# A two-layer graph attention kernel: the first three blocks' neighbours split by source column and gathered in two parts

**Profiler page.** How to read it: one execution, slowest core, us unless ns; L and a number is a source line. 1 busy time by engine, 2 the same in 40 slices (tenths; PEclk the granted TensorE clock), 3 DMA queues, 4 the chain that set the end, 5 groups by cost and what they waited for, 6 DMA issues and landing times.

```text
span 393.5 us, 5227 instructions
## 1 busy us (share of the span) xinstructions
PE 344.1 (87%) x1656; PEld 213.8 (54%) x1656; DVE 322.2 (82%) x816; ACT 199.8 (51%) x449; POOL 186.6 (47%) x178
## 2 busy tenths in 40 slices
PE   0899899999999988999999934699989999999970
PEld 0444645555444644788888813456545655665540
DVE  2999999985978477777988687778899999999772
ACT  3975874466430224555654321122446776677780
POOL 7776558777771000000000047888778878770000
PEclk9999999999999999999999975899999999999995
DMA  6999464436994402921111237665675776662014
GB/s 250 373 384 378 177 214 121 185 126 160 229 231 92 145 0 66 383 106 66 57 55 57 82 110 209 177 171 161 172 191 164 201 215 209 182 205 82 27 56 142
DMA packets 34758, 65.10 MB, mean 165 GB/s; under 512 B 15649, under 2 KB 16801, under 8 KB 32673
## 3 DMA queue, kind: packets, MB, share of 16 engines
q1 hardware_dynamic: 25632, 42.45, 32.1%
q0 software_dynamic: 9088, 22.20, 20.5%
HBM read 53.50 MB, written 8.52 MB: 158 GB/s over the span
## 4 chain that ended last, share of the span: by engine, by line
PE 41%; DVE 26%; POOL 13%; issue 7%; ACT 6%; DMA 5%; SPq 0%; DVEq 0%; ACTq 0%; POOLq 0%
PE ps L639 17%; PE ps L841 15%; POOL adjT L607 9%; DVE adjT L2006 8%; POOL pr L530 5%; DMA arenaA<-in_x_dram 2%; DVE arenaC L1878 2%; DVE adjT L1876 2%; DVE ps L1936 2%; DVE arenaA L1942 2%; DVE ps L1929 2%; PE ps L621 2%; PE ps L830 2%; DVE arenaB L1845 2%; ACT adjT L1015 1%
## 5 line engine op out<-in xcount | busy, mean ns | idle before, releaser
L639 PE MATMUL ps<-arenaB,adjT 128*128 128x512 f16 x512 | 115.6, 379 | 2.7 <-ACT adjT L1015 1.6
L530 POOL DMA_INDIRECT pr<-in_adj_dram,aidx x79 | 82.0, 1038 | 30.6 <-issue 23.0
L607 POOL DMA_INDIRECT adjT<-seqtab,eidx x64 | 77.2, 1206 | 19.5 <-issue 19.5
L955 PE MATMUL ps<-adjT,arenaB 128*128 128x264 f32 x256 | 67.9, 412 | 18.5 <-DVE adjT L2006 14.1
L639 PEld LDWEIGHTS ps<-arenaB,adjT 128*128 128x128 f16 x512 | 48.8, 98 | 59.9 <-ACT adjT L1015 3.2
L607 POOL DMA_INDIRECT adjT<-seqtab,near x16 | 21.5, 1341 | 107.6 <-DMA seqtab<-arenaA 102.9
L955 PEld LDWEIGHTS ps<-adjT,arenaB 128*128 128x128 f32 x256 | 49.4, 200 | 41.1 <-DVE ps L1936 21.1
L841 PE MATMUL ps<-stage 128*128 128x272 f32 x256 | 61.5, 394 | 0.1
L868 PE MATMUL ps<-adjT 128*128 128x512 f32 x120 | 54.1, 593 | 1.0 <-ACT ps L1135 1.0
L841 PEld LDWEIGHTS ps<-stage 128*128 128x128 f32 x256 | 47.4, 190 | 9.5 <-ACT stage L1104 0.8
L2006 DVE TENSOR_TENSOR adjT<-adjT 128x1024 f32<-128x1024 f32 (+2 forms) x35 | 47.9, 1373 | 2.3 <-ACT adjT L1231 1.9
(11 more groups left out here) (277 smaller groups left out, 486.7 us busy)
## 6 DMA issues: line engine op xcount, KB each, us to landing
stage<-in_adj_dram SPq DMA_DIRECT2D x16, 1024.0 KB, 6.1
seqtab<-arenaA SPq DMA_DIRECT2D x16, 264.0 KB, 2.0
arenaA<-in_x_dram SPq DMA_DIRECT2D x4, 1024.0 KB, 12.0
out_dram<-arenaC SPq DMA_DIRECT2D x16, 256.0 KB, 3.5
arenaB<-in_x_dram SPq DMA_DIRECT2D x1, 1536.0 KB, 10.6
pr<-in_adj_dram,aidx POOLq DMA_INDIRECT x79
arenaC<-in_L_gnn_Wq_dram SPq DMA_DIRECT2D x1, 1024.0 KB, 16.6
arenaC<-in_L_gnn_Wk_dram SPq DMA_DIRECT2D x1, 1024.0 KB, 20.0
```

What stands on the lines that cost most here:

```text
L530: g.indirect_dma_start(out=avals[:, t:t + 1], out_offset=None, in_=adj_flat, in_offset=bass.IndirectOffsetOnAxis(ap=aidx[:, t:t + 1], axis ...
L607: g.indirect_dma_start(out=Grow[:, b % GR, k, :], out_offset=None, in_=seqtab, in_offset=bass.IndirectOffsetOnAxis(ap=source, axis=0)).the ...
L639: ins = t.matmul(bank(4 + b % 2), adjT[:, b, j, :], xsplit[:, w, j, :], start=(j == 0 and w == 0), stop=(j == NB - 1 and w == 1))
L955: ins = t.matmul(bank(2 * (b % 2) + c, HALF), ehot[:, b % HOTS, k - 1, :], Grow[:, b % GR, k, c * HALF:(c + 1) * HALF], start=False, stop= ...
```

**Timings so far.**

| | before |
|---|---|
| median of 3 runs (lowest, highest) | 396.0 us (394.48, 397.65) |
| profiled execution | 395.34 us |
| its span in the profile | 393.5 us |
| busy: PE, DVE, ACT, POOL | 344.1, 322.2, 199.8, 186.6 us |
| chain that ended last, by engine | PE 41%, DVE 26%, POOL 13%, issue 7%, ACT 6%, DMA 5% |
| L607, gathers from `seqtab` by `eidx`, x64 | 77.2 us, mean 1206 ns |
| L607, gathers by `near`, x16 | 21.5 us, mean 1341 ns |
| L475, stores to `seqtab`, x16 | 264 KB each, 2.0 us to landing |

**Reference program.**

```python
x = _layernorm(x + _L0_gnn_ref(x, adj, pairs, Wq, bq, Wk, bk))
x = _layernorm(x + _L1_gnn_ref(x, adj, W_seq, a1, a2, W_out, b_out))

def _L1_gnn_ref(x, adj, W_seq, a1, a2, W_out, b_out):
    seq = (x @ W_seq).reshape(N, H, DH)                    # N 2048, H 16, DH 32
    score1 = jnp.einsum('nhd,d->hn', seq, a1)
    score2 = jnp.einsum('nhd,d->hn', seq, a2)
    scores = leaky_relu(score1[:, :, None] + score2[:, None, :], 0.2)
    scores = scores + (1.0 - adj)[None, :, :] * MASK_VAL
    attn = jax.nn.softmax(scores, axis=-1)
    hidden = jnp.einsum('hij,jhd->ihd', attn, seq).reshape(N, D_IN)
    return jax.nn.elu(hidden @ W_out + b_out)
```

**Change tried.** For blocks 0 to 2 the lists hold, instead of the column, 2049 minus the column, so that each list begins with the lowest column. Their edges are split at column 1664 (the first 13 blocks of the table). The `near` slot and three of the packed slots take edges below it and are gathered as soon as 13 blocks are stored; the fourth packed slot takes the edges above it and is gathered when all 16 are. DVE and ACT work on these blocks in two parts, (0, 4) and (4, 5); before, only block 0 was in two parts, (0, 3) and (3, 5). Some small operations on DVE make the split counts and positions. There are four buffers of gathered rows, and the order of the first operations of the second layer on DVE and ACT is another. Without the renaming of buffers and semaphores:

```diff
-    GR = 3
-    KW = 18 + 32
-    FEW = 3
+    GR = 4
+    KW = 18 + 32 + 1
+    EARLY = 3
+    CUT = NB - 3
...
         def parts_of(b):
 
-            return ((0, FEW), (FEW, GE)) if b == 0 else ((0, GE),)
+            return ((0, KE), (KE, GE)) if b < EARLY else ((0, GE),)
+
+        def nth_part(b, lo):
+
+            return sum(len(parts_of(a)) for a in range(b)) + 1 + (lo > 0)
+
+        def table_stored(eng):
+            eng.wait_ge(tab_first, 16 * CUT)
+            eng.wait_ge(tab_store, 16 * (NB - CUT))
 
         def lots_of(b):
 
-            return tuple((k, k + 1) for k in range(GE)) if b == 0 else ((0, 2), (2, GE))
+            if b == 0:
+                return tuple((k, k + 1) for k in range(GE))
+            return ((0, 2), (2, KE), (KE, GE)) if b < EARLY else ((0, 2), (2, GE))
...
-                sp.dma_start(seqtab[b * P:(b + 1) * P, :], rows_of[:, b, :]).then_inc(tab_store, 16)
+                sp.dma_start(seqtab[b * P:(b + 1) * P, :], rows_of[:, b, :]).then_inc(tab_first if b < CUT else tab_store, 16)
...
             with pool.If(misfit < 1):
-                pool.wait_ge(tab_store, 16 * NB)
-                for b in range(NB):
+                def gather(b, k, landed, table=seqtab):
+                    source = near[:, b:b + 1] if k == 0 else eidx[:, b * KE + k - 1:b * KE + k]
+                    g.indirect_dma_start(out=Grow[:, b % GR, k, :], out_offset=None, in_=table,
+                                         in_offset=bass.IndirectOffsetOnAxis(ap=source, axis=0)
+                                         ).then_inc(landed, 16)
+
+                pool.wait_ge(edges_made, 1)
+                pool.wait_ge(tab_first, 16 * CUT)
+                for b in range(EARLY):
+                    for k in range(KE):
+                        gather(b, k, e_low[b], seqtab[0:CUT * P, :])
+                pool.wait_ge(tab_store, 16 * (NB - CUT))
+                for b in range(EARLY):
+                    gather(b, KE, e_high[b])
+                for b in range(EARLY, NB):
                     if b % 4 == 0:
                         pool.wait_ge(edges_made, b // 4 + 1)
                     if b >= GR:
                         pool.wait_ge(e_agg, b - GR + 1)
                     for k in range(GE):
-                        landed = e_first[k // FEW] if b == 0 else e_gather[b % GR]
-                        source = near[:, b:b + 1] if k == 0 else eidx[:, b * KE + k - 1:b * KE + k]
-                        g.indirect_dma_start(out=Grow[:, b % GR, k, :], out_offset=None, in_=seqtab,
-                                             in_offset=bass.IndirectOffsetOnAxis(ap=source, axis=0)
-                                             ).then_inc(landed, 16)
+                        gather(b, k, e_gather[b % GR])
...
             def count_rows():
                 pe.wait_ge(cnt_made, 1)
-                t.matmul(ps[:, 3, 0:NB], below[:], mv[:, :, 0], start=True, stop=True)
-                t.matmul(ps[:, 3, NB:2 * NB], ones[:], mv[:, :, 0], start=True, stop=True)
+                n = NB + EARLY
+                t.matmul(ps[:, 3, 0:n], below[:], counts[:, 0, :], start=True, stop=True)
+                t.matmul(ps[:, 3, n:2 * n], ones[:], counts[:, 1, :], start=True, stop=True)
...
                     for b in range(NB):
                         for lo, hi in parts_of(b):
-                            n = b + 1 + (b > 0 or lo > 0)
+                            n = nth_part(b, lo)
                             a0, a2 = (earg[:, i, lo * H1:hi * H1] for i in (0, 2))
                             act.wait_ge(e_arg, n)
                             if n >= 2:
@@ -1229,6 +1252,9 @@
                             s.activation(a2, a0, ACT.Relu, scale=-1.0).then_inc(e_cap, 1)
                             act.wait_ge(e_cap, n)
                             s.activation(G[:, b % GR, lo * H1:hi * H1, D1], a2, ACT.Exp, scale=-1.0).then_inc(e_exp, 1)
+                            if n == 1:
+                                act.wait_ge(self_made, 1)
+                                s.activation(sa[:, 2], sa[:, 1], ACT.Exp).then_inc(self_exp, 1)
...
+                found, rest = top[:, 0], top[:, 1]
+                if b < EARLY:
+                    link(v.tensor_scalar(top[:, 1], top[:, 0], -1.0, N + 1.0, ALU.mult, ALU.add))
+                    link(v.scalar_tensor_tensor(top[:, 1], top[:, 0], 0.0, top[:, 1], ALU.is_gt, ALU.mult))
+                    found, rest = top[:, 1], top[:, 0]
+                link(v.max(ek[:, b, 0:8], found))
+                link(v.match_replace(rest, ek[:, b, 0:8], found, 0.0))
+                v.max(ek[:, b, 8:16], rest)
...
+            def split_lists():
+
+                rank, some = ek[:, 0:EARLY, 0:16], top[:, 0, 0:EARLY * 16].rearrange("p (b k) -> p b k", b=EARLY)
+                v.memset(ek[:, :, KW - 1:KW], 0.0)
+                link(v.tensor_scalar(some, rank, (NB - CUT) * P + 0.5, None, ALU.is_gt))
+                link(v.tensor_reduce(fromlow[:, 0, :], some, X, ALU.add))
+                link(v.tensor_scalar(counts[:, 0, 0:EARLY], fromlow[:, 0, :], -1.0, 0.0, ALU.add, ALU.max))
+                v.tensor_scalar_add(counts[:, 1, 0:EARLY], counts[:, 0, 0:EARLY], 1.0)
+                dve.wait_ge(row_cast, EARLY)
+                dve.wait_ge(row_listed, EARLY)
+                link(v.tensor_tensor(fromlow[:, 1, :], deg[:, 0, 0:EARLY], deg[:, 1, 0:EARLY], ALU.subtract))
+                link(v.tensor_tensor(counts[:, 0, NB:NB + EARLY], fromlow[:, 1, :], fromlow[:, 0, :], ALU.subtract))
+                v.tensor_scalar_add(counts[:, 1, NB:NB + EARLY], counts[:, 0, NB:NB + EARLY], KE - 1.0)
+                link(v.tensor_scalar(some, rank, -1.0, N + 1.0, ALU.mult, ALU.add))
+                link(v.scalar_tensor_tensor(rank, rank, 0.0, some, ALU.is_gt, ALU.mult))
+                link(v.tensor_scalar(fromlow[:, 1, :], ek[:, 0:EARLY, 0], 1.0, float(CUT * P), ALU.max, ALU.min))
+                v.tensor_scalar_add(near[:, 0:EARLY], fromlow[:, 1, :], -1.0)
+                v.tensor_scalar(lacks[:, 0:EARLY], fromlow[:, 0, :], 0.5, NONE, ALU.is_lt, ALU.mult)
...
             def judge():
 
-                v.tensor_tensor(eend[:, 1, :], eend[:, 0, :], mv[:, :, 0], ALU.add)
+                v.tensor_tensor(eend[:, 1, :], eend[:, 0, :], counts[:, 0, 0:NB], ALU.add)
                 v.tensor_scalar(bad[:, 0:1], bad[:, 0:1], 0.0, None, ALU.is_gt)
                 v.tensor_scalar(bad[:, 1:2], bad[:, 1:2], 16.0, None, ALU.is_gt)
                 link(v.tensor_scalar(bad[:, 2:3], bad[:, 2:3], float(KE * P), None, ALU.is_gt))
                 v.tensor_reduce(bad[:, 3:4], bad[:, 0:3], X, ALU.add).then_inc(bad_made, 1)
+                v.scalar_tensor_tensor(ek[:, 0:EARLY, KW - 1], hend[:, 0, :], 0.5, fromlow[:, 0, :], ALU.add, ALU.subtract)
+                link(v.tensor_tensor(hend[:, 1, :], hend[:, 0, :], counts[:, 0, NB:NB + EARLY], ALU.add))
...
+            split_lists()
             list_keys(NB - 1)
...
+                    n = KE * P
+                    if b < EARLY:
+                        n -= P
+                        v.tensor_scalar(span[:, b % 2, n:], iota[:, n:n + P], hend[:, 0, b:b + 1], hend[:, 1, b:b + 1],
+                                        ALU.max, ALU.min)
+                    link(v.tensor_scalar(span[:, b % 2, 0:n], iota[:, 0:n], eend[:, 0, b:b + 1], eend[:, 1, b:b + 1],
                                          ALU.max, ALU.min))
                     v.tensor_tensor(span[:, b % 2], span[:, b % 2], iota[:, 0:KE * P], ALU.is_equal).then_inc(span_made, 1)
...
+                        if c == 0:
+                            last = spot[:, 0].rearrange("p (q k) -> p q k", q=4)[:, 0:EARLY, KE - 1]
+                            starts = sp_.rearrange("p (q k) c -> p q k c", q=4)[:, 0:EARLY, KE - 1, KW - 1]
+                            link(v.scalar_tensor_tensor(last, rowid[:, KE - 1:KE].to_broadcast([P, EARLY]), 2.0, starts,
+                                                        ALU.add, ALU.subtract))
...
+                def self_rest():
+
+                    v.tensor_tensor(sa[:, 0], sa[:, 2], sa[:, 3], ALU.subtract).then_inc(self_arg, 1)
                     dve.wait_ge(self_arg, 5)
                     v.tensor_scalar_min(sa[:, 1], sa[:, 0], 0.0).then_inc(self_made, 1)
+
+                def self_parts():
+
+                    dve.wait_ge(self_exp, 1)
+                    v.tensor_tensor(selfp, sa[:, 2], deg[:, 1, :].unsqueeze(2).to_broadcast([P, NB, H1]),
+                                    ALU.mult).then_inc(self_kept, 1)
...
                 def sparse():
                     sp_args[0] = 0
                     dve.wait_ge(edges_made, NB // 4 - 1)
+                    dve.wait_ge(seq_made, 2 * NB)
+                    dve.wait_ge(x_evac, NB)
                     self_args()
                     largest(0)
-                    dve.wait_ge(self_exp, 1)
-                    v.tensor_tensor(selfp, sa[:, 2], deg[:, 1, :].unsqueeze(2).to_broadcast([P, NB, H1]),
```

(87 more changed lines are left out.)

5 lines of the change are left out of this document (removed).

**Outcome.** New time over old: 0.9881, so faster.

| | before | changed |
|---|---|---|
| median (lowest, highest) | 395.69 us (394.48, 397.65) | 391.09 us (390.72, 391.31) |
| ratio, 95% interval | | 0.9881 (0.9854 to 0.9908) |
| profiled execution | 395.34 us | 390.72 us |
| its span in the profile | 393.5 us | 388.9 us |

A forecast was written before the change was run, and what follows sets the result against it. DVE was taken as the bound from 281 to 366 us, and its waits for POOL's gathers from 230 to 273 us. 6.6 - 1.2 - 0.8 - 0.4 = 4.2 us off gave 391.5 us, range 388 to 395 us.

The forecast's parts named there:

- The direction: Whole kernel: faster, with chance 0.52 of over 1% faster, 0.41 of within 1% and 0.07 of over 1% slower.
- main cause: Second layer, 230 to 273 us: early gathers end DVE's waits for gathered rows, 6.6 us in five pieces, all on the path.
- the waits for ACT: Split blocks in the second layer: new DVE waits for ACT's exponential, with the extra scaling operation, add about 0.8 us.
- the work in the first stage: Small DVE operations splitting the lists, some 2.5 us, mostly fit a 2.14 us wait before the last list; 0.4 us left.
- When the gathers run: Before the second layer: thirteen blocks stored at about 217 us, twelve gathers out by about 232 us, three late by 236 us.
- POOL too fast: Second layer, after the early gathers: POOL needs some 6.3 us for a block, DVE about 8 us.
- The second argument step: Blocks 1 and 2, second layer: three added operations of about 0.2 us each per block, 1.2 us for both.
- The steady pace: From 281 to 366 us, DVE is the bound, busy 82.34 of 85.00 us; expected to stay as it is.
- The other side of the forecast: From 230 to 273 us: PE becomes the bound and early gathers delay last stores, about 398 us; no separate chance given.

**Why the prediction was right, and where it was not.**

The forecast was 391.5 us; 391.09 us was measured, against 395.69 us before. The direction and its main cause were right. That the sum came within 0.4 us is luck: two terms, the waits for ACT and the work in the first stage, were wrong by some 2.5 us each in the profile, and they went opposite ways.

**The main cause: DVE no longer waits for gathered rows.** In the old kernel's second layer DVE waited 6.6 us in five pieces for rows that POOL had not fetched, since POOL's first gather had to wait for the last store of the table. In the changed kernel POOL starts with 13 of 16 blocks stored, 8.6 us earlier, and no such wait is left. With the same kernel but every gather behind the last store, the 6.6 us came back and it took 396.8 us, 2.4 us more than the old kernel and 7.1 to 7.8 us more, by ratio, than with the early start. So the early start brings the whole gain, and the rest of the change, taken together, is a cost without it.

**When the gathers run: too early in the forecast, and POOL too fast.** It had the thirteenth block stored at 217 us, all twelve early gathers out by 232 us and the three late ones by 236 us. The first started at 221.8 us, the last of the twelve at 235.9 us, and the late ones were out at 241.0 us: in the old kernel, too, the thirteenth store landed only at about 218.7 us, and the stages ahead took 2.8 us more. After that POOL was to need 6.3 us for a block and DVE 8. POOL took 7.1 to 9.0 us and DVE 6.7 to 7.4 us. A gather normally takes 0.95 us with 0.30 us of issue, which gives 6.3 us for five, but all 20 gathers of over 2 us between 215 and 335 us in the two profiles began 0.39 to 0.52 us after DVE had begun a scaling of 1536 columns, 1.75 us long. The reason given for the vanished waits was therefore wrong in part: POOL is no faster than DVE here, and what feeds DVE is its lead, still 8 to 10 us between the end of a block's last issue and its use. With one block early that lead was too short, and 2.6 us of waits came up.

**Waits for ACT: the wrong sign.** The forecast booked 0.8 us for new waits for the exponential together with an extra scaling operation. DVE had three of them in this stretch before, 0.63, 0.59 and 0.71 us, 1.9 us together, and has none after, because the new order puts other work (one-hot matrices, a row's own share or a division) between the arguments and the scaling. With that order undone in the first three blocks, four waits of 2.3 us in all came up and the kernel took 393.1 us, 3.1 to 3.7 us more by ratio. The missing step was to walk through the new order and ask what stands behind each argument; the diff showed it. With late gathers the waits for ACT were gone too, and the stretch from the end of the norm stage to the division of block 4 was 54.1 us in place of 55.2; that little was lost again, since the stages ahead took longer.

**The second argument step: right.** 1.2 us were booked for two blocks. In the trace each second step takes 0.51 us from its first operation to the next other work (249.66 to 250.17 us, 256.66 to 257.18 us), 1.0 us for both. The sum of the stretch agrees: 6.6 + 1.9 = 8.5 us of waits vanished, and an estimated 0.6 us with them, since an operation that need not wait starts some 0.08 us before the one ahead of it ends, at eight places. The stretch is 8.0 us shorter, which leaves about 1.1 us of added work. Splitting nine more blocks cost 9 us: 4.6 us of such steps and 6.7 us of waits for ACT, less 2.3 us at the end of the kernel that are not explained. The Trainium skill ("VectorE: DVE Perf Modes", section "The TRN2 errata") gives (N + 151) / 0.96 ns for an fp32 operation, measured at N of 512 and 2048; carried down to N = 16 this is an estimate of 174 ns. The trace agrees, with 0.18 us for 16 columns against 0.24 to 0.30 us for 80, so a part with a fifth of the columns has more than half of the price.

**The first stage: booked far too small.** The forecast booked 0.4 us for all list work, on the ground that DVE waits 2.14 us before its last list. That is true of the operations that split the lists: they ran from 115.9 to 118.0 us in that gap, and the last list started as long after the one before as it used to. But the six operations that turn the first three lists run at 20 to 37 us, where DVE has no such gap. Put alone into the old kernel, they cost 1.4 us (ratio 1.0035, 1.0020 to 1.0049); with a reversed index, made once in a free moment, in their place the changed kernel took 388.05 us. In the profile the norm stage ended 2.8 us later than before, 1.6 to 3.7 us over six profiles of kernels with this first stage. 1.4 us of it is the lists. In two profiles with these six operations, one of them of the old kernel, more came on top: PE stood still 2.3 to 2.4 us for ACT at 40 to 42 us, 1.4 us in the old kernel, and was then granted only half its clock (0.50, the level of 1.2 GHz) from 44 to 46 us, which put the following rows 1.7 us further back. In the profile of the changed kernel that is compared here PE stood still 2.3 us as well and kept a clock of 1.00. Its other 1.4 us are open: DVE saw the last of the pairs' values 3.7 us after the end of POOL's issue and not 2.7 us. That time was 2.8 to 4.1 us in kernels with the same first stage and 2.3 to 3.4 us with the reversed index, so it scatters from profile to profile and the lists alone do not explain it.

**The steady pace stayed**, as forecast: from block 4's division to the end it was 110.2 us before and 110.8 us after.

**PE did not become the bound.** The other side of the forecast had PE, at a granted clock of 0.80 from 230 to 273 us, take over and the time reach 398 us. The granted clock was 0.84 there, DVE was busy 39.64 of 43 us, and it waited for no sum of PE in that stretch. The early gathers did delay the last stores of the table, as that side had it: the last three took 3.7 us each to land, against 2.0 us before. It cost nothing, since POOL and DVE had other work until then. That the time rose by 9 us when work was added to DVE in nine more blocks, most of it from 281 us on, where PE is busy 82 of 85 us, says the same of the later stretch.

**The fourth buffer**, of which the forecast said nothing, is worth nothing in the old kernel (ratio 0.9991, 0.9977 to 1.0005) and 1.7 to 2.3 us in the changed one, where with three buffers POOL stood still for 7.6 us and DVE waited 1.6 us for rows.

Two blocks early with the reversed index were lowest, 387.86 us (ratio 0.9808, 0.9791 to 0.9825), though not clearly below three blocks with it (0.9836, 0.9810 to 0.9862); one block early was too little, 389.89 us, with 2.6 us of waits for rows.

**What to carry to other kernels.**

When a stage starts on a full table but its first consumers need only part of it, let the transfers start on the part, and check in the trace that the consumer then has nothing else to wait for: the gain is its vanished waits, here 6.6 us, less what the split adds. Take the producer's pace from a stretch in which the consumer works: here gathers took up to 2.2 us beside DVE's scalings and 0.95 us without. Price a small operation by the stretch in which it runs, not by the stage's mean slack: 0.47 us per list passed to the end in full at 20 to 37 us, and 2 us of others vanished in a gap at 116 us. A buffer that is worth nothing alone can be worth 2 us once the wait that covered it is gone, so measure such parts inside the changed kernel and not only in the old one. The order of work was worth over 3 us inside the changed kernel; alone in the old one it was not measured.

**What the runs showed of the hardware.**

- Gathers of 128 rows of 2112 bytes that POOL issues one after the other follow each other every 1.25 us (0.95 us, then 0.30 us of issue), but some take 1.4 to 2.2 us. From 215 to 335 us in the profiles before and after, all 20 gathers of 2.05 to 2.18 us began 0.39 to 0.52 us after DVE had begun a 1.75 us scaling of 1536 f32 columns, and most of those of 1.2 to 1.9 us overlapped one of 1024 columns (1.2 us); five of 1.43 to 1.46 us overlapped neither. No run tested whether the scaling is the cause.
- Stores of 264 KB to the table landed 2.0 us after their issue in the old kernel's last three blocks, and 3.7 us after it in the changed kernel, where gathers ran at the same time.
- PE's granted clock was 0.50 from 44 to 46 us in two profiles, after PE had stood still 2.3 and 2.4 us; in others it stood still 2.3 us and kept 1.00.
- An argument operation on 16 columns took 0.17 to 0.18 us, on 64 columns 0.22 to 0.28 us and on 80 columns 0.24 to 0.30 us on DVE.
- A wait of DVE for ACT's two steps of the exponential was 0.54 to 0.71 us where ACT was free, and up to 0.92 us where ACT also had the ELU work.
